# A graph layer and a Mamba-2 block on eight cores: the call order of four engines laid out anew

## What was changed

Only the lists of calls change, on TensorE, ScalarE, VectorE and GpSimd; every function, buffer and wait stays. The diff, cut to typical parts:

```diff
         @block.gpsimd
             scaled_c(0, 0)
-            scaled_c(0, 1)
             decayed_x(0, 0)
             decayed_x(0, 1)
+            scaled_c(0, 1)
...
             bias(2)
-            scaled_c(1, 3)
+            bias(3)
             scaled_c(2, 0)
...
-            rms_pow(2)
             decayed_x(3, 2)
             scaled_c(3, 2)
-            bias(3)
+            scaled_c(3, 3)
             decayed_x(3, 3)
-            scaled_c(3, 3)
+            rms_pow(2)
             rms_pow(3)
...
         @block.scalar
             relu(3)
-            table(ACT.Exp, 5)
             relu(4)
+            relu(5)
             mirrored(0)
-            relu(5)
+            mirrored(1)
...
             relu(25)
-            a_exp()
+            table(ACT.Silu, 2)
             graph_product(0)
             norm2(0)
             normed_t(0)
+            table(ACT.Silu, 0)
+            a_exp()
+            table(ACT.Exp, 7)
             exp_dt(0)
...
             exp_l(0, 0)
-            exp_e(0, 1)
-            table(ACT.Silu, 0)
             silu_x(0, 0)
...
             square(3, 1)
-            table(ACT.Silu, 4)
             square(4, 1)
...
         @block.vector
             add(0)
             stats(0)
-            stats(1)
             add(1)
             add(2)
             add(3)
+            add(4)
             degree(0)
-            add(4)
+            diagonal(0)
+            stats(1)
             normed_x(0)
-            diagonal(0)
             add(5)
+            add(6)
             degree(1)
+            diagonal(1)
             normed_x(1)
-            diagonal(1)
-            add(6)
+            add(7)
...
             operands(3, 3)
             next_state(3, 2)
+            skip(3, 2)
             decayed_g(3, 3)
-            skip(3, 2)
...
         @block.tensor
             diagonal_t(0)
+            diagonal_t(1)
+            product(0, 1)
             mirror(0)
-            diagonal_t(1)
+            diagonal_t(2)
+            mirror(1)
+            product(0, 0)
             product(0, 2)
-            diagonal_t(2)
-            product(0, 0)
             product(0, 3)
-            product(0, 1)
-            mirror(1)
-            product(1, 0)
-            diagonal_t(3)
+            mirror(2)
             product(1, 1)
             product(1, 2)
-            mirror(2)
+            product(1, 3)
+            diagonal_t(3)
+            product(1, 0)
+            product(2, 2)
+            product(2, 1)
             product(2, 3)
...
             normed(1)
             project(0, 3)
+            decay_l(0, 1)
             steps(1)
+            project(1, 0)
+            product(15, 2)
+            decay_e(0, 1)
             chunk_in(0, 0)
...
-            decay_l(2, 0)
+            chunk_out(1, 2)
+            normed(3)
             decay_e(2, 0)
-            normed(3)
-            chunk_out(1, 2)
             output(0)
             steps(3)
+            decay_l(2, 0)
             chunk_out(1, 3)
```

More of the change, by code:

```diff
@@ L649, in _ @@
             relu(12)
-            table(ACT.Exp, 3)
+            relu(13)
             mirrored(14)
-            relu(13)
             mirrored(15)
             relu(14)
+            mirrored(16)
+            mirrored(17)
             relu(15)
-            mirrored(16)
             relu(16)
-            mirrored(17)
             relu(17)
@@ L717, in _ @@
             exp_l(0, 3)
-            table(ACT.Silu, 2)
             silu_z(1, 1)
             norm2(2)
+            silu_z(1, 0)
             silu_x(1, 0)
-            silu_z(1, 0)
             normed_t(2)
-            table(ACT.Exp, 1)
             exp_l(1, 0)
@@ L745, in _ @@
             silu_z(2, 0)
+            silu_z(2, 1)
+            table(ACT.Silu, 4)
+            table(ACT.Silu, 6)
             normed_t(3)
-            silu_z(2, 1)
             silu_x(2, 0)
@@ L750, in _ @@
             silu_x(2, 1)
+            exp_dt(3)
             exp_e(2, 0)
-            exp_dt(3)
             exp_l(2, 0)
@@ L760, in _ @@
             tap3(3, 2)
-            exp_e(2, 1)
+            cum_t(3)
+            table(ACT.Exp, 5)
             exp_l(2, 3)
             exp_e(2, 2)
-            cum_t(3)
+            exp_l(3, 0)
             exp_e(2, 3)
-            exp_l(3, 0)
             silu_x(3, 0)
@@ L778, in _ @@
             exp_e(3, 2)
+            exp_e(3, 3)
+            table(ACT.Exp, 3)
+            table(ACT.Exp, 1)
             exp_l(3, 3)
-            exp_e(3, 3)
             square(3, 0)
             square(3, 1)
-            table(ACT.Silu, 4)
             square(4, 1)
@@ L1093, in _ @@
             stats(11)
+            stats(12)
             degree(8)
-            stats(12)
+            diagonal(8)
             normed_x(8)
+            add(19)
             stats(13)
-            add(19)
-            diagonal(8)
             stats(14)
@@ L1103, in _ @@
             degree(9)
-            diagonal(9)
             add(21)
-            normed_x(9)
             degree(10)
             add(22)
+            normed_x(9)
+            diagonal(9)
+            add(23)
+            degree(11)
+            degree(12)
+            normed_x(10)
             diagonal(10)
[L1110 to L1113, removed]
+            diagonal(11)
+            add(24)
             normed_x(11)
-            add(24)
-            diagonal(11)
             normed_x(12)
+            degree(13)
             diagonal(12)
-            degree(13)
             add(25)
-            degree(14)
             diagonal(13)
             normed_x(13)
+            degree(14)
             degree(15)
+            normed_x(14)
             diagonal(14)
-            normed_x(14)
+            diagonal(15)
             normed_x(15)
-            diagonal(15)
             gnn(0)
@@ L1138, in _ @@
             link(0, 1)
+            a_neg()
             link(0, 2)
@@ L1186, in _ @@
             conv_tap(1, 0, 2)
+            conv_tap(1, 2, 2)
+            operands(0, 1)
+            skip(0, 0)
             next_state(0, 0)
-            conv_tap(1, 2, 2)
-            skip(0, 0)
             gnn(2)
@@ L1195, in _ @@
             conv_tap(1, 0, 1)
+            operands(0, 2)
+            shift2(2)
+            operands(0, 3)
+            next_state(0, 1)
+            skip(0, 1)
             conv_tap(1, 0, 0)
-            shift2(2)
-            operands(0, 2)
             conv_tap(1, 2, 1)
-            skip(0, 1)
-            next_state(0, 1)
-            operands(0, 3)
             conv_tap(1, 1, 2)
@@ L1559, in _ @@
             mirror(4)
-            product(2, 2)
             mirror(5)
+            product(2, 0)
             mirror(6)
+            mirror(7)
+            mirror(8)
             diagonal_t(4)
-            mirror(7)
-            product(2, 1)
-            mirror(8)
+            product(3, 1)
             mirror(9)
-            product(3, 2)
[L1569 to L1574, removed]
+            mirror(10)
+            product(3, 3)
+            diagonal_t(5)
+            mirror(11)
+            mirror(12)
+            product(3, 2)
             mirror(13)
-            product(3, 3)
             mirror(14)
-            product(4, 1)
[L1579 to L1586, removed]
+            product(3, 0)
+            mirror(15)
+            product(4, 0)
+            diagonal_t(6)
+            product(4, 2)
+            product(4, 3)
+            mirror(16)
+            product(4, 1)
+            mirror(17)
             diagonal_t(7)
             product(5, 3)
+            product(5, 2)
             product(5, 1)
-            mirror(17)
-            product(4, 0)
             mirror(18)
@@ L1594, in _ @@
             mirror(20)
+            product(6, 2)
+            mirror(21)
+            mirror(22)
             diagonal_t(8)
-            mirror(21)
-            product(6, 2)
+            product(6, 0)
+            product(6, 3)
             product(7, 1)
-            mirror(22)
-            product(7, 2)
-            product(6, 3)
             mirror(23)
             mirror(24)
+            mirror(25)
             diagonal_t(9)
             product(6, 1)
-            mirror(25)
-            product(6, 0)
+            product(7, 2)
+            product(8, 0)
             mirror(26)
+            mirror(27)
+            diagonal_t(10)
+            product(8, 1)
+            diagonal_t(11)
             product(7, 3)
-            diagonal_t(10)
-            product(8, 0)
-            mirror(27)
-            diagonal_t(11)
-            product(8, 1)
+            mirror(28)
+            diagonal_t(12)
             product(7, 0)
-            diagonal_t(12)
-            mirror(28)
             mirror(29)
+            diagonal_t(13)
             mirror(30)
+            mirror(31)
             product(9, 0)
-            diagonal_t(13)
-            mirror(31)
+            diagonal_t(14)
             mirror(32)
-            diagonal_t(14)
             mirror(33)
@@ L1630, in _ @@
             mirror(35)
+            product(10, 0)
             product(12, 0)
-            product(10, 0)
```

(31 more changed lines are left out.)

190 lines of the change are left out of this document (91 added, 99 removed).

## The program it belongs to

```python
# x: (8, 2048, 128), adj: (2048, 2048); _layernorm, _silu as usual
def gnn(H, W, A):
    HW = H @ W
    A_norm = relu((A + A.T) * 0.5)
    D = sum(A_norm, axis=1)                      # degree
    d_inv_sqrt = where(D > 0, D ** -0.5, 0)
    DAD = d_inv_sqrt[:, None] * A_norm * d_inv_sqrt[None, :]
    return relu((eye(N) - DAD) @ HW)

def mamba2_block(x, ...):                        # 4 heads of 64, state 64, chunks of 128
    z, xBC, dt = split(x @ W_in)
    xBC = silu(conv_b + causal_conv(xBC, 4 taps))
    xh, B, C = split(xBC)
    dt = softplus(dt + dt_bias); dA = dt * -exp(A_log)
    L = exp(segsum(dA)); xdt = xh * dt
    Y_diag = einsum(C, B, L, xdt)
    # scan over 16 chunks: h = h * chunk_decay + states
    Y = (Y_diag + C @ prevs * exp(A_cum) + xh * D) * silu(z)
    Y = Y * rsqrt(mean(Y * Y) + EPS) * norm_w
    return (Y @ W_out) @ W_lin + b_lin

x = x + gnn(_layernorm(x), gnn_W, adj)
out = x + mamba2_block(_layernorm(x), ...)
```

## The kernel as it stood

| | before |
|---|---|
| time, median of 3 runs | 185.08 us (184.96 to 187.81) |
| the profiled execution | span 186.9 us on the slowest core (182.0 to 186.9 us over the cores) |
| TensorE busy (weight loads beside it) | 164.4 us, 88% (104.9 us, 56%) |
| VectorE busy | 135.5 us, 72% |
| ScalarE busy | 121.8 us, 65% |
| GpSimd busy | 80.8 us, 43% |
| chain that ended last | PE 79%, DMA 9%, DVE 6% |
| HBM read | 18.50 MB |
| granted clock, core 0 / core 4 | 0.998 / 0.954 |

### One profiled run, no edit

One profiled execution on the slowest core, in us unless ns is written; L12 is line 12 of the kernel. 1 busy time (PEld: TensorE's weight loads), 2 busy tenths in 40 slices (PEclk: granted clock), 3 DMA queues, 4 the chain that ended last, 5 costly groups with the idle time before them and its releaser, 6 DMA issues.

```text
span 186.9 us, 3484 instructions; the slowest of 8 cores (182.0 to 186.9 us)
## 1 busy us (share of the span) xinstructions
PE 164.4 (88%) x1016; PEld 104.9 (56%) x1016; DVE 135.5 (72%) x446; ACT 121.8 (65%) x313; POOL 80.8 (43%) x116
## 2 busy tenths in 40 slices
PE   0101988999999999999999999999998998999994
PEld 0001335664665655555455757477585576588884
DVE  0436675767698992618957999999999998747763
ACT  2106258995866961146999779999789947772460
POOL 7904222123421771220412184167962867078712
PEclk9999999999999999999999999999999985888887
DMA  4999999999999000000030003000005000302022
GB/s 92 294 299 334 321 320 345 331 303 304 349 320 322 35 5 0 0 0 0 4 84 0 4 4 73 11 0 4 0 14 130 2 4 2 86 0 58 1 56 58
DMA packets 11330, 21.34 MB, mean 114 GB/s; under 512 B 1200, under 2 KB 4528, under 8 KB 11312
## 3 DMA queue, kind: packets, MB, share of 16 engines
q1 hardware_dynamic: 11312, 21.12, 37.0%
HBM read 18.50 MB, written 1.05 MB: 105 GB/s over the span
## 4 chain that ended last, share of the span: by engine, by line
PE 79%; DMA 9%; DVE 6%; SPq 2%; issue 1%; ACT 1%; DVEq 0%
PE bank L1359 26%; PE bank L1433 10%; PE bank L1344 7%; DMA work<-in_adj 6%; PE bank L1494 5%; PE bank L1504 5%; PE bank L1538 5%; DMA x<-in_x 4%; PE bank L1524 3%; PE bank L1384 2%; PE bank L1498 2%; PE bank L1458 2%; PE bank L1460 2%; PE bank L1480 2%; PE bank L1446 1%; PE bank L1399 1%
## 5 line engine op out<-in xcount | busy, mean ns | idle before, releaser
L1359 PE MATMUL bank<-graph,xd 128*128 128x512 f32 x128 | 62.9, 610 | 4.7 <-DVE graph L840 3.7
L1359 PEld LDWEIGHTS bank<-graph,xd 128*128 128x128 f32 x128 | 22.2, 196 | 21.5 <-issue 13.9
L523 ACT ACTIVATE graph<-graph 128x512 f32<-128x512 f32 (+7 forms) x26 | 19.7, 758 | 21.9 <-DVE graph L815 16.2
L371 POOL TENSOR_TENSOR rsd<-deg,half 128x1 f32<-128x1 f32 x16 | 11.0, 687 | 41.4 <-DVE deg L831 41.4
L969 DVE SCALAR_TENSOR_TENSOR graph<-graph,w_late 128x512 f32<-128x512 f32 x36 | 28.4, 811 | 0.1
L1433 PE MATMUL bank<-xnT,w_late 128*128 128x512 f32 x40 | 22.0, 633 | 0.1
L530 ACT ACTIVATE graph<-bank 128x512 f32<-128x512 f32 (+3 forms) x36 | 18.6, 523 | 4.7 <-PE bank L1344 4.6
L404 POOL TENSOR_TENSOR graph<-Ex,graph 128x256 f32<-128x256 f32 x16 | 12.8, 801 | 20.5 <-ACT Ex L601 15.7
L1344 PEld LDWEIGHTS bank<-ident,graph 128*128 128x128 f32 x120 | 14.4, 141 | 11.4 <-issue 8.1
L611 ACT ACTIVATE graph<-bank,ncum 128x128 f32<-128x128 f32 x64 | 18.3, 377 | 3.1 <-PE bank L1460 2.8
L1344 PE MATMUL bank<-ident,graph 128*128 128x128 f32 x120 | 17.5, 275 | 1.1 <-ACT graph L523 1.1
(11 more groups left out here) (118 smaller groups left out, 349.1 us busy)
## 6 DMA issues: line engine op xcount, KB each, us to landing
graph<-in_adj SPq DMA_DIRECT2D x5, 448.0 KB, 11.7
work<-in_adj SPq DMA_DIRECT2D x5, 384.0 KB, 13.0
graph<-in_adj SPq DMA_DIRECT2D x5, 384.0 KB, 13.8
work<-in_adj SPq DMA_DIRECT2D x7, 256.0 KB, 10.9
work<-in_adj SPq DMA_DIRECT2D x4, 448.0 KB, 10.6
work<-in_adj SPq DMA_DIRECT2D x5, 320.0 KB, 13.4
graph<-in_adj SPq DMA_DIRECT2D x5, 320.0 KB, 13.1
graph<-in_adj SPq DMA_DIRECT2D x6, 256.0 KB, 5.8
```

The lines of the kernel that those rows point to most:

```text
L523: a_.activation(cols, cols, ACT.Relu, accum_out=rsp[:, j, slot:slot + 1]).then_inc(relu_done, 1)
L1359: ins = t_.matmul(p_lap[q][:, :], xd[:, k, :], S_[:, k, q * LT:(q + 1) * LT], start=(k == 0), stop=(k == KT - 1))
```

## On the chip

The edit saved 1.0% of the run time.

The changed kernel takes 184.32 us (median of 19 runs) where the kernel before, run beside it, takes 186.24 us (19 runs). The ratio is 0.9895, with an interval of 0.9865 to 0.9925: about 1.05% faster, 1.9 us between the medians, and so within 2%. A second measurement of the same changed kernel, told among the experiments, gave 0.9856 (0.9788 to 0.9925). Medians are of all executions, while ratios leave out those in the slower state, in which a die or a core shows a lower granted clock, so a quotient of two medians can differ from the ratio beside it.

What follows compares the result with a forecast made beforehand. The prediction took TensorE to bound the kernel almost everywhere, busy 109.83 of 110.00 us from 30 to 140 us. Its sum, 185.1 - 0.4 + 0.2 - 0.8 = 184.1 us, was given as 184.0 us, range 181.0 to 187.2 us.

Steps and rivals of the forecast that it cites:

- The start, predicted at 0.4 us: First rows on TensorE: one more product of row 1 done in idle time before 28.66 us gives back about 0.4 us.
- the old wait at 28.66 us: TensorE before the third row's products: idle at times until 28.66 us, where they start behind a late transfer.
- The later degree(0): Start, VectorE: degree(0) after add(4) comes about 2 us later, and the first products with it; counted as 0.
- The slower case that the prediction named: First rows starved by later degrees, 2 us passing to the end with an exposed table load: 188.4 us; slower by over 2%: 0.08.
- only the two ends, or stalls hidden in busy time: Whole kernel: a new order removes no work, so it wins only before 30 us, after 140 us, or in hidden stalls.
- ScalarE's tables, predicted at +0.2 us: ScalarE: a 1.28 us table load moves before the first exp_dt, into 1.56 us of idle; 0 to 0.3 us lost.
- The removed load near the end: ScalarE at 178.44 us: this table load goes away, nearly free because 0.94 us of idle time followed it.
- The tail, predicted at 0.8 us: End of kernel: bias addition leaves GpSimd's last chunk, and skips and states are reordered; a gain of 0.8 us.

## Looking back

### Why the prediction was nearly right in the time and wrong in its terms

The measured time, 184.32 us, lies 0.3 us from the predicted 184.0 us and within 181.0 to 187.2 us, and the direction holds. The nearness is luck. The sum started from 185.1 us, the median of three executions of the kernel before, and came to 184.1 us, given as 184.0; beside the changed kernel the kernel before took 186.24 us, and the gain was 1.9 us instead of 1.1. In a second measurement, in which nearly all transfers were on time, the changed kernel took 182.46 us. Both ends of the kernel gained more than their terms had, and what carried the gain at the end was for the most part not what the prediction named.

**The main cause.** The new order closes waits of TensorE at two places: at the start, mainly at 28 to 30 us, where ready products now run ahead of those that waited for VectorE's operands, and from about 140 us on, where TensorE waited for VectorE's skip, for VectorE's chain of small operations behind the fourth group's cumulative sums and for ScalarE. The two parts are of nearly equal size, 1.5 us each in the traces, and each appears with the other taken out. With the new lists of TensorE, VectorE and ScalarE for the first stage alone, the kernel took 183.30 us against 185.58 us (ratio 0.9883). With the new lists of all four engines behind that stage alone, it took 183.77 us against 185.61 us (0.9913). With both, 182.46 us against 185.61 us (0.9856), and 184.32 against 186.24 us (0.9895) in the result. The milestones from the traces, in us: the first copy is ScalarE's first copy of a finished quarter of the graph product, where the first stage ends, as the mean of eight cores; the stretch from there to the last compute instruction is the mean of cores with a granted clock of at least 0.995 (of the kernel before these are two, with 106.8 and 107.6 us):

| lists that are new | first copy | copy to last instruction | ratio of the time |
|---|---|---|---|
| none | 72.7 | 107.2 | 1 |
| first stage | 71.2 | 107.1 | 0.9883 |
| behind the first stage | 72.5 | 105.6 | 0.9913 |
| all, second measurement | 71.4 | 105.7 | 0.9856 |
| all, the result | 72.6 | 105.8 | 0.9895 |
| the tail, all engines | 72.6 | 107.0 | 0.9977 |
| two VectorE calls at the tail's step chain | 72.6 | 106.8 | 0.9976 |
| all but two calls ahead of the tail's step chain | 71.3 | 106.4 | 0.9843 |
| TensorE's, first stage | 76.8 | 107.1 | 1.0214 |

**The start, predicted at 0.4 us, is worth about 1.4 us.** The step was that one more product done in TensorE's idle time ahead of the third row's products gives back 0.4 us. The term was mis-sized twice. A product is two passes of 512 columns: eight passes start at 27.84 us and the work behind them at 31.27 us, so a pass takes 3.43 / 8 = 0.43 us and a product 0.86 us. And the new order fills not one wait but all: TensorE's loss at 28 to 30 us falls from 1.09 to 0.02 us in the mean of the cores, and four smaller losses of nearly 0.4 us in sum, between 30 and 70 us, go to zero. Together that is about 1.4 us, and the copy comes 1.3 to 1.5 us earlier wherever the transfers were on time. The prediction also put the old wait at 28.66 us down to a late transfer; its row names VectorE's operand (xd). In the result's profile some transfers were late: TensorE lost 0.95 us at 45 to 50 us, and only 0.15 us were left at the copy. On three cores, the slowest among them, the last output also landed late, 3.9 to 4.1 us from the last compute instruction to the end of the span against 2.3 to 2.8 us on the other five. That was hardly one execution's accident: 18 of the result's 19 executions took 183.46 us or more, and the four of the second measurement 181.87 to 183.46 us. What made those transfers late stays open.

This gain doesn't belong to any one of the calls tried alone. TensorE takes its matmuls in the listed order, so a ready product behind a waiting one does nothing. The Trainium skill states this rule on its page "TensorE: Matmul & The Clock Gate", section "Step-by-step: what each phase is for": only weight loads are pulled ahead, the matmuls stay in program order. The traces agree: with one product of row 1 alone moved up (`product(1, 3)`), this idle time, the hole at 28 to 30 us, shrank from about 1 us to 0.21 us; but a wait of 0.40 us opened at 45.89 us where that product had stood, and the time stayed the same (1.0017). With one addition of VectorE moved behind the third row's input, the wait went over to the relu of that addition (1.02 us), and the time grew (1.006).

**The later degree(0) cost nothing, as predicted, but the danger was elsewhere.** It came at 17.52 us instead of 15.54 us. The slower case that the prediction named, the first rows starved and 188.4 us, didn't occur with all lists changed. A like time, 188.77 us, did occur when TensorE alone had its new first list: its mirrors then waited 4.3 us on one core for ScalarE's relus, and the first copy came 4.1 us later. With the new lists of VectorE and ScalarE beside it, the same TensorE list gained 1.5 us at the copy; which of the two it needs wasn't separated.

**That only the two ends, or stalls hidden in busy time, had something to give held.** The prediction took this from TensorE being busy for 109.83 of 110.00 us between 30 and 140 us. In that stretch the new order closes only the four small losses of nearly 0.4 us, which the profile shows as busy time. Behind the first copy, both orders can be compared where they have done exactly the same matmuls, counted from the copy. At the fifth chunk the new order is 0.4 us behind (54.5 against 54.1 us), as TensorE has a new wait of 0.66 us for VectorE's parts. At the eighth it is 0.6 us ahead (68.1 against 68.8 us), because the old order waits there for VectorE's skip, 0.84 us that end at 141.57 us on core 0, and the new order doesn't. So the gain behind the copy starts at 140 us.

**ScalarE's tables, predicted at +0.2 us, cost nothing.** The prediction gave 0 to 0.3 us to the load that moves to just before the first exp_dt. It fits into the idle time there: from the first copy to VectorE's input for exp_dt takes 10.9 us, and to the first group's last link 13.5 us, in both kernels. The removed load near the end was free too: the squares behind it still wait for VectorE, now with 3.41 us of idle time.

**The tail, predicted at 0.8 us, is worth about 1.5 us, for the most part by another mechanism, and only with the lists ahead of it.** The prediction gave the 0.8 us to the bias that leaves GpSimd's last chunk and to reordered skips and states. The skip's part shows: 0.6 us of the gain are there at the eighth chunk. The rest comes at and behind VectorE's step chain for the fourth group (the small operations that make its time steps), which the prediction didn't name. In the old order a convolution tap stood between the chain's last two links, and TensorE stood idle ahead of the fourth cumulative sum: 1.14 us on the three cores where the tap took 1.76 us (the long hole), and 0.30 to 0.56 us where it took 0.74 us (the short one). A core with the long hole gained 1.3 us there, one with 0.55 us 0.5 us. With two calls of VectorE (the tap and a result) put back in front of that chain in the changed kernel, the stretch from copy to end grew from 105.7 to 106.4 us. With these two moved alone in the old kernel, the trace gave 0.4 us and the time a ratio of 0.9976, which can't be told from one. The same holds for the whole new tail alone (0.9977): there TensorE's waits went from 2.5 us only to 2.2 us on one core, because the wait for VectorE's skip grew from 0.8 to 2.2 us. With all the new lists behind the first copy, they fell to 1.2 us. So the lists between the first copy and the tail are needed; they weren't tried without the tail, nor was the bias on GpSimd alone.

**The sum.** The start was given 0.4 us and has about 1.4 us when transfers are on time; all behind the first copy was given 0.6 us (0.8 less 0.2) and has 1.5 us. Both errors go the same way. The time still came out near the forecast because late transfers took back most of the start's gain in the result, and because the kernel before took 186.24 us and not the 185.1 us of the sum.

### What to carry to other kernels

When all engines run their lists strictly in order, a wait that one engine shows is closed only by an order in which its feeders deliver in the same sequence; a call or a list moved on one engine alone moved the wait or made it longer (1.006, 1.0017 and 1.0214 here, where the lists of three engines together gave 0.9883 for the same stage). When two orders are compared by a milestone, it has to be a place at which both have done the same work: the eighth chunk is one, and the seventh isn't, as the new order puts behind it calls that the old one has ahead of it. A busy share can hide small losses, here nearly 0.4 us in four places: count start to start over pieces of known length, and sum the waits by group. And judge a tail's chain together with the stretch that feeds it: the tail alone was worth nothing that could be measured, and the same lists behind new lists for the stretch before them were part of 1.5 us.

### What the runs showed of the hardware that was not expected

**Small VectorE instructions stretch beside GpSimd.** The last link of the step chain (L939, 128x16) takes 0.18 us when GpSimd is between instructions; in before it took 0.59 us on core 1 and 1.23 us on core 0, in both cases beside a GpSimd tensor operation. The convolution tap (L969, 128x512) takes 0.75 us mostly in such a gap (core 6 of after), and 1.57 and 1.76 us beside one of 1.28 or 1.31 us. Core 0 of before, in the timeline:

```profile
148.69 1.67 POOL L423 TENSOR_TENSOR work<-work 128x512 f32<-128x512 f32 x1 [0.89 <-ACT work L619]
149.16 1.23 DVE L939 TENSOR_TENSOR dA<-dtv,aneg 128x16 f32<-128x16 f32 x1
```

On its page "GPSIMD Engine Reference", section "Key points", the Trainium skill says that GpSimd shares its SBUF interfaces with VectorE, and that they contend when a VectorE instruction has two SBUF inputs. L939 has two, and its 0.18 against 1.23 us agrees. Not every overlap stretches: L933, also with two such inputs, kept 0.16 us on core 1 of before as a GpSimd operation began, and on core 0 a tap that ran from 148.50 us kept 0.74 us although GpSimd's operation began at 148.69 us. In both places the VectorE instruction that came next was the one stretched, the tap on core 1 and L939 on core 0, and this decides between the long hole and the short one.

**The clock fell behind an idle time of 1.14 us, on some cores.** Core 1 of before, in stretches from this idle time ahead of the fourth cumulative sum on (columns as in the stretches above):

```profile
149.00:153.00 4.00, 2.86 (x36) 2.33 (x35) 4.00 (x12) 3.08 (x11) 3.06 (x3) 1.00 0.00 0
153.00:161.00 8.00, 7.52 (x58) 5.26 (x58) 6.42 (x16) 4.10 (x12) 4.78 (x5) 0.57 0.01 3
```

From 154.0 us the granted clock was at its lower level, 1.2 GHz, for 6.8 us, and the core took 185.5 us where cores 0 and 2 took 182.0 and 182.1 us. Core 3 did the same; core 2 had the same hole of 1.14 us and did not. In the profiles of the five kernels with the old tail, leaving out cores 4 to 7 of before, it fell behind the hole on 4 of the 18 cores with a hole of 1.13 to 1.14 us and on none of the 18 with about 0.56 us. Over the executions compared, a core's mean clock was below 0.985 in 13 of 520 cases for the six kernels with this hole (all 13 in before and in the two with one addition or one product moved), and in 0 of 416 for the four without it, the changed kernel among them. That is an association: no pair of runs differed in the hole alone, and a shorter fall of 3.4 us also came at 143 and 144 us, ahead of the hole, once in a kernel without it.

How much of the result's 1.9 us this is stays open, as the clocks of its executions of before aren't on record. Of 52 later executions of before, the 18 with a core below 0.985 all took 186.09 us or more, and the other 34 took at most 186.68 us. In the result's series 7 of 19 took 187.0 us or more; without them its median is 185.5 instead of 186.24 us. So up to 0.7 us may be the clock. Without the clock the gain is there too: in the second measurement, cores with a clock of at least 0.995 took 179.7 us in the mean, and those of the kernel before beside it 182.1 us.
